# A new order of tasks, PSUM banks and engines in an eight-core decoder layer

### Which function is being tuned?

```python
n = layernorm(x)                                   # part 1: binding attention in the Fourier domain
q, k, v = (unit(n @ W.T + b) for W, b in ...)      # unit: every Fourier coefficient divided by its magnitude
s = cumsum(ifft(fft(k) * fft(v)), axis=rows)
x = x + ifft(fft(s) * conj(fft(q)))

Qp = layernorm(x) @ Wq + bq                        # part 2: cross attention, 16 heads of 16
Kp = ctx @ Wk + bk
Vp = Kp @ Wv + bv
O = Qp + softmax(Qh @ Kh.T / 4) @ Vh               # by head
O = layernorm(O) * g0 + b0
O = O + gelu(O @ Wo + bo)
x = x + layernorm(O) * g1 + b1

h = layernorm(x)                                   # part 3: token mixing FFN
hp = h shifted down by one row
r = sigmoid((mu_r * h + (1 - mu_r) * hp) @ Wr.T)
k = (mu_k * h + (1 - mu_k) * hp) @ Wk.T
x = x + r * (relu(k) ** 2 @ Wv.T)
```

### What was edited?

The set of computed values stays the same, apart from the zero matmuls. Every engine's list gets another order, the banks are dealt anew, and some tasks move: among others `h_norm(0)`, `kv_imag(0)`, `kv_imag(1)`, `bind(0)`, `bind(1)`, `g_imag(0)` from VectorE to GpSimd; `unit(0..2)`, `bound_low(0)`, `bound_low(1)`, `kv_real(0)`, `c_low(0)`, `q_low(0)`, `g_real(2)` and `weight_low(1)`, `weight_low(3)` from GpSimd to VectorE; `h2_norm(0)` and `h3_norm(1)` from VectorE to ScalarE; `y_sum(1)`, `y_sum(2)` from GpSimd to VectorE. The zero matmuls go from 110 to 68. Semaphore `w_lo` becomes one per weight, `neg_done` is merged into `var_done` and `wv_halved` into `w_hi`. The diff, cut to its core:

```diff
...
 
 
 BANK = {
-    "fold": (4, 5, 2),
-    "turn_h": (1, 5, 6, 0),
-    "spec_q": (7, 5, 6, 7),
-    "cumsum": (2, 2, 5, 2),
-    "turn_g": (7, 0, 7, 3),
-    "inverse": (3, 7, 2, 3),
...
+    "spec_q": (2, 0, 5, 0),
+    "cumsum": (0, 2, 0, 6),
+    "turn_g": (6, 7, 1, 6),
+    "inverse": (1, 1, 7, 2),
+    "turn_h2": (5, 5, 5, 0),
+    "proj_q": (5, 2, 2, 3),
+    "turn_q": (0, 7, 3, 4),
+    "proj_k": (4, 1, 4, 5),
...
             load_aw(0)
             load_consts()
+            load_x(0)
             load_aw(1)
-            load_raw(0)
-            load_raw(1)
             load_c(0)
             load_aw(2)
+            load_raw(0)
+            load_x(1)
             load_x(2)
+            load_raw(1)
             load_raw(2)
-            load_x(1)
+            load_rows()
+            load_c(1)
+            load_raw(3)
             load_x(3)
-            load_raw(3)
-            load_c(1)
             load_c(2)
-            load_rows()
             store_k(0)
             stack_k(0)
+            store_k(1)
+            stack_k(1)
             store_q_hi(0)
-            store_k(1)
             store_q_lo(0)
             stack_q_hi(0)
+            load_c(3)
             stack_q_lo(0)
-            stack_k(1)
+            store_k(2)
+            stack_k(2)
             store_q_hi(1)
-            store_k(2)
             store_q_lo(1)
             stack_q_hi(1)
             stack_q_lo(1)
-            load_c(3)
             store_m(0)
+            store_q_lo(2)
+            store_k(3)
             stack_m(0)
             store_q_hi(2)
-            stack_k(2)
-            store_q_lo(2)
             stack_q_hi(2)
             stack_q_lo(2)
             store_m(1)
-            store_k(3)
-            stack_m(1)
             store_q_hi(3)
             store_q_lo(3)
+            stack_m(1)
+            load_ffn(0)
             stack_k(3)
             stack_q_hi(3)
             stack_q_lo(3)
-            load_ffn(0)
+            load_ffn(1)
             store_m(2)
-            load_ffn(1)
             load_ffn(2)
+            load_ffn(3)
             stack_m(2)
             store_m(3)
             stack_m(3)
-            load_ffn(3)
             store_y(0)
             store_y(1)
...
                 pe.wait_ge(k2_done, b + 1)
                 full_rows_times(bank(BANK["ffn_v"][b]), k2, wvf_sb, vf_mm)
 
             keep_warm(26, 0)
             fold(0)
+            keep_warm(8, 3)
             fold(1)
             turn_h(0)
-            proj_k(0)
             fold(2)
             spec_kv(0, 0)
             spec_kv(0, 1)
             spec_q(0)
+            proj_k(0)
             turn_h(1)
-            proj_k(1)
-            proj_v(0)
+            keep_warm(10, 5)
             spec_kv(1, 0)
             spec_kv(1, 1)
+            spec_q(1)
+            proj_k(1)
             turn_h(2)
-            spec_q(1)
-            keep_warm(15, 0)
             cumsum(0)
+            proj_v(0)
             spec_kv(2, 0)
+            turn_g(0)
             spec_kv(2, 1)
-            turn_g(0)
+            inverse(0)
             spec_q(2)
-            keep_warm(5, 2)
-            inverse(0)
+            proj_v(1)
             turn_h(3)
-            keep_warm(8, 4)
             cumsum(1)
-            keep_warm(6, 3)
+            keep_warm(6, 0)
+            turn_h2(0)
             spec_kv(3, 0)
-            turn_h2(0)
+            proj_q(0)
             spec_kv(3, 1)
             turn_g(1)
-            proj_q(0)
+            spec_q(3)
             inverse(1)
             cumsum(2)
+            keep_warm(5, 3)
             turn_q(0)
-            spec_q(3)
-            proj_v(1)
+            proj_k(2)
+            keep_warm(8, 3)
             turn_g(2)
-            proj_k(2)
+            keep_warm(5, 3)
             turn_h2(1)
+            max_scores(0, 0)
             inverse(2)
             proj_q(1)
-            max_scores(0, 0)
             max_scores(0, 1)
-            keep_warm(8, 0)
             max_scores(0, 2)
+            proj_v(2)
             max_scores(0, 3)
-            keep_warm(2, 6)
+            turn_q(1)
             max_scores(0, 4)
-            proj_v(2)
-            keep_warm(3, 2)
+            cumsum(3)
+            turn_h2(2)
             max_scores(0, 5)
-            turn_h2(2)
             max_scores(0, 6)
-            keep_warm(5, 3)
             max_scores(0, 7)
-            turn_q(1)
-            keep_warm(4, 6)
-            cumsum(3)
-            keep_warm(5, 4)
+            proj_k(3)
+            proj_q(2)
+            turn_g(3)
+            turn_m(0)
             max_scores(1, 0)
             max_scores(1, 1)
-            turn_m(0)
+            inverse(3)
             max_scores(1, 2)
-            proj_q(2)
             max_scores(1, 3)
-            turn_g(3)
+            turn_q(2)
+            exp_scores(0, 0)
+            exp_scores(0, 1)
+            exp_scores(0, 2)
             max_scores(1, 4)
-            proj_k(3)
+            turn_h2(3)
             max_scores(1, 5)
             max_scores(1, 6)
-            exp_scores(0, 0)
-            inverse(3)
-            exp_scores(0, 1)
-            exp_scores(0, 2)
+            attend(0, 0)
...
             weight_high(1)
-            h_high(0)
-            fold_high(1)
+            fold_high(2)
             weight_high(2)
-            k_high(0)
-            weight_high(3)
-            c_high(1)
-            fold_high(2)
             spec_kv_out(0, 0)
             spec_kv_out(0, 1)
+            weight_high(3)
             spec_q_out(0)
+            c_high(1)
             h_high(1)
             log_squares(0)
             magnitudes(0)
             log_magnitudes(0)
+            k_high(0)
+            inverses(0)
             spec_kv_out(1, 0)
-            inverses(0)
             spec_kv_out(1, 1)
             bound_high(0)
             spec_q_out(1)
+            c_high(2)
             h_high(2)
+            sums_out(0)
             log_squares(1)
-            sums_out(0)
             magnitudes(1)
+            k_high(1)
             log_magnitudes(1)
+            g_high(0)
+            inverses(1)
             spec_kv_out(2, 0)
-            inverses(1)
-            g_high(0)
             spec_kv_out(2, 1)
+            bound_high(1)
             spec_q_out(2)
-            bound_high(1)
+            h_high(3)
+            h2_norm(0)
+            sums_out(1)
             log_squares(2)
-            h_high(3)
+            h2_high(0)
             magnitudes(2)
-            sums_out(1)
             log_magnitudes(2)
...
+            row_sums_of(0)
             x_stats(0)
-            row_sums_of(0)
             x_moments(0)
             row_sums_of(1)
-            h_norm(v, 0)
+            row_sums_of(2)
             fold_low(0)
-            row_sums_of(2)
+            c_low(v, 0)
+            fold_low(1)
             h_low(0)
-            fold_low(1)
             x_stats(1)
             set_ident()
             x_moments(1)
-            k_low(0)
             fold_low(2)
+            weight_low(v, 1)
+            x_stats(2)
             h_norm(v, 1)
-            c_low(v, 1)
-            x_stats(2)
-            kv_imag(v, 0)
+            x_moments(2)
+            kv_real(v, 0)
             squares_added(0)
             h_low(1)
-            x_moments(2)
+            c_low(v, 1)
             x_stats(3)
+            weight_low(v, 3)
             kv_real_sum(v, 0)
+            log_kv(v, 0)
             h_norm(v, 2)
-            log_kv(v, 0)
-            v_out(0)
-            bind(v, 0)
+            x_moments(3)
+            k_low(0)
+            unit(v, 0)
             kv_real(v, 1)
+            bound_low(v, 0)
             squares_added(1)
+            kv_real_sum(v, 1)
             h_low(2)
-            x_moments(3)
-            kv_imag(v, 1)
             g_real(v, 0)
-            g_imag(v, 0)
-            kv_imag_sum(v, 1)
-            g_imag_sum(v, 0)
+            g_real_sum(v, 0)
+            k_low(1)
             log_kv(v, 1)
-            h_norm(v, 3)
-            bind(v, 1)
             g_low(0)
-            kv_real(v, 2)
-            squares_added(2)
+            unit(v, 1)
             residual(0)
             x1_stats(0)
             x1_moments(0)
+            h_norm(v, 3)
+            bound_low(v, 1)
+            kv_real(v, 2)
+            squares_added(2)
             h_low(3)
+            v_out(0)
+            kv_imag_sum(v, 2)
+            h2_low(0)
+            g_real(v, 1)
             kv_real_sum(v, 2)
-            h2_norm(0)
+            x1_plus_b1(v, 0)
             log_kv(v, 2)
-            g_real(v, 1)
-            g_imag_sum(v, 1)
-            h2_low(0)
-            k_low(1)
+            g_real_sum(v, 1)
+            c_low(v, 2)
+            q_low(v, 0)
+            v_out(1)
             g_low(1)
-            x1_plus_b1(v, 0)
+            unit(v, 2)
             bound_low(v, 2)
+            kv_real(v, 3)
+            squares_added(3)
             residual(1)
-            c_low(v, 2)
+            kv_real_sum(v, 3)
             x1_stats(1)
```

(227 more changed lines are left out.)

152 lines of the change are left out of this document (72 added, 80 removed), and 16 rows, old and new, of tables (N_PAIR, T_PAIR).

### What did one profiled run look like?

How to read it: one execution, slowest core, us unless ns; L and a number is a source line. 1 busy time by engine, 2 the same in 40 slices (tenths; PEclk the granted TensorE clock), 3 DMA queues, 4 the chain that set the end, 5 groups by cost and what they waited for, 6 DMA issues and landing times.

```text
span 198.9 us, 3628 instructions; the slowest of 8 cores (193.7 to 198.9 us)
## 1 busy us (share of the span) xinstructions
PE 165.6 (83%) x1218; PEld 127.2 (64%) x1218; DVE 153.4 (77%) x321; ACT 118.5 (60%) x183; POOL 105.8 (53%) x161
## 2 busy tenths in 40 slices
PE   8299989398689868849984999399989999789991
PEld 5279977287469756638843856266657557577880
DVE  0479998889989899856972588279888988998662
ACT  2046777394878665524484579537997995633330
POOL 3066495749586879983172010340482476855231
PEclk9859999979999999975997599889999999999999
DMA  6894247000005997740792359803020000000022
GB/s 133 256 259 132 78 144 152 0 0 2 2 3 211 134 155 242 139 75 20 182 215 30 125 160 216 211 16 113 0 62 13 2 3 0 2 0 0 0 105 105
DMA packets 16393, 18.38 MB, mean 92 GB/s; under 512 B 1528, under 2 KB 13560, under 8 KB 16376
## 3 DMA queue, kind: packets, MB, share of 16 engines
q1 hardware_dynamic: 16376, 18.17, 37.7%
HBM read 12.72 MB, written 5.44 MB: 91 GB/s over the span
## 4 chain that ended last, share of the span: by engine, by line
PE 33%; DVE 21%; DMA 15%; ACT 8%; issue 8%; POOL 7%; SPq 4%; DVEq 0%; ACTq 0%; POOLq 0%
DMA q_stack<-q_scratch 8%; PE banks L630 7%; DMA q_scratch<-q_parts 5%; PE banks L750 5%; PE banks L621 4%; PE banks L650 4%; SPq L473 3%; DMA ident_sb<-in_squares 3%; PE banks L790 2%; ACT probs L1180 2%; PE banks L837 2%; PE banks L773 2%; DVE mag L1457 2%; DVE mag L1456 2%; DVE h_sb L1636 1%
## 5 line engine op out<-in xcount | busy, mean ns | idle before, releaser
L1509 DVE TENSOR_REDUCE neg_max<-banks 128x4 f32<-128x1024 f32 x32 | 37.7, 1218 | 17.0 <-PE banks L750 16.8
L1180 ACT ACTIVATE probs<-banks 128x1024 f32<-128x1024 f32 x32 | 31.4, 1026 | 4.5 <-PE banks L773 4.3
L750 PE MATMUL banks<-k_stack,q_stack 48*128 48x256 f32 x128 | 16.1, 357 | 9.4 <-DMA q_stack<-q_scratch 8.8
L750 PEld LDWEIGHTS banks<-k_stack,q_stack 48*128 48x128 f32 x128 | 10.9, 221 | 14.2 <-DMA q_stack<-q_scratch 9.5
L790 PE MATMUL banks<-probs,v_sb 128*32 128x256 f32 x256 | 18.0, 400 | 0.5 <-ACT probs L1180 0.4
L639 PE MATMUL banks<-still 128*128 128x256 bf16 x110 | 16.9, 301 | 1.8 <-DVE still L1397 1.0
L669 PE MATMUL banks<-wf,hT 128*128 128x512 f32 x48 | 14.0, 444 | 3.7 <-DVE hT L1447 3.7
L773 PE MATMUL banks<-q_stack,k_stack 51*128 51x256 f32 x128 | 14.1, 317 | 0.7 <-ACT probs L1180 0.4
L639 PEld LDWEIGHTS banks<-still 128*128 128x128 bf16 x110 | 10.9, 108 | 5.1 <-DVE x L1466 1.0
L669 PEld LDWEIGHTS banks<-wf,hT 128*128 128x128 f32 x48 | 9.9, 214 | 6.4 <-issue 4.3
L1908 POOL TENSOR_TENSOR kv_odd<-kv_odd,eps_sb 128x2 f32<-128x2 f32 x12 | 3.1, 256 | 19.8 <-DVE kv_odd L1539 19.8
(11 more groups left out here) (190 smaller groups left out, 453.4 us busy)
## 6 DMA issues: line engine op xcount, KB each, us to landing
q_stack<-q_scratch SPq DMA_DIRECT2D x24, 128.0 KB, 4.9
k_scratch<-k_parts SPq DMA_DIRECT2D x4, 512.0 KB, 4.2
k_stack<-k_scratch SPq DMA_DIRECT2D x8, 256.0 KB, 4.9
q_scratch<-q_parts SPq DMA_DIRECT2D x8, 256.0 KB, 2.8
x_sb<-in_x SPq DMA_DIRECT2D x4, 256.0 KB, 8.5
cT<-in_ctx SPq DMA_DIRECT2D x4, 256.0 KB, 4.3
k_stack<-k_scratch SPq DMA_DIRECT2D x8, 128.0 KB, 4.0
out_rows<-x_sb SPq DMA_DIRECT2D x4, 256.0 KB, 2.1
```

The lines of the kernel that those rows point to most:

```text
L750: last = pe.matmul(to[:, 512 * c + s * S:512 * c + (s + 1) * S], q_stack[here, b % R, j, s * P:(s + 1) * P], k_stack[here, b % R, j], star ...
L1180: act.activation(probs[:, 2 * (j % 4):2 * (j % 4) + 2].rearrange("p h s n -> p (h s n)"), pairs[T_PAIR[b][j]][:], ACT.Exp, scale=SOFTMAX_S ...
L1509: v.tensor_reduce(neg_max[:, b % R, :, 2 * j:2 * j + 2].rearrange("p s c -> p c s"), pairs[N_PAIR[b][j]][:].rearrange("p (c s n) -> p c s ...
```

### What were the times without the change?

| | before |
|---|---|
| median of 3 runs | 201.97 us |
| profiled execution, span of the slowest core (3) | 198.9 us |
| spans of the 8 cores | 193.7 to 198.9 us |
| mean granted clock of the 8 cores | 0.923 to 0.969 |
| PE busy | 165.6 us (83%), 1218 matmuls |
| VectorE (DVE) busy | 153.4 us (77%), 321 instructions |
| ScalarE (ACT) busy | 118.5 us (60%), 183 instructions |
| GpSimd (POOL) busy | 105.8 us (53%), 161 instructions |
| moved by DMA | 18.38 MB |
| chain that ended last | PE 33%, DVE 21%, DMA 15%, ACT 8%, issue 8%, POOL 7% |

### What did the forecast say?

The prediction took a chain through the first batches, paced by when each batch's q is written out and stacked, to bound the kernel. Sum: 202 - 3 (earlier batch 0) - 5 (middle) + 3 (dense part) = 197 us, range 190 to 204 us.

### Did it help?

Faster: a run takes 5.2% less time than it did.

The changed kernel takes 190.25 us, the median of 4 runs (189.95 to 191.61), beside 202.38 us for the kernel before (4 runs, 200.5 to 205.87). The ratio is 0.948, with a 95% interval of 0.941 to 0.956. By the medians that is 12.1 us less, by the ratio some 10.5 us; 5 had been forecast.

The account below looks back on a forecast made before the run.

Parts of the forecast that it names:

- not one busy engine but the chain through the first batches bounds the kernel: From 80 to 120 us: no engine sets the pace, but the time at which each batch's q is written out and stacked.
- residual(0) comes earlier on VectorE: VectorE's list before residual(0): about 16 us of work out and 10 us in.
- 3 us from an earlier batch 0: Ahead of the first scores: VectorE's shorter list starts batch 0's scores some 3 us earlier.
- 6 us net: VectorE before residual(0): estimated work dropped or deferred, about 16 us, less work taken on, 10 us.
- half of the lead would be lost again on the way to the scores: Between residual(0) and batch 0's scores: h2_low(0) stands behind more work and gives half of 6 us back.
- 5 us in the middle: On PE, turn_q(1) behind four score pairs instead of eight, turn_q(2) before the first exponentials: 5 of 16.6 us waits saved.
- 3 us given back in the dense part: From 140 us on, engines are dense and the final FFN chain keeps its order: 3 of 8 us lost.
- The dropped zero matmuls: On PE, 110 to 68 dummy matmuls, 12.6 us, mostly in idle time: counted as nothing.
- The feared blocking in SyncE's queue: One late k blocks q; batches 1 and 2 some 5 us later, 207 us; chance 0.18 for slower by over 2%.

### Why was the prediction right in its direction and too small in its size?

The forecast was 197 us, in a range of 190 to 204 us, with faster as the likeliest outcome; 190.25 us was measured, at the edge of that range.

**What the change gained by.** The main cause is the new head of the kernel, everything up to the first score matmuls. With the new head alone the kernel took 196.97 us beside 203.48 (ratio 0.963, 0.945 to 0.981); with the new order behind the first scores alone, 203.05 us (0.992, 0.985 to 0.999). Inside the head the traces place the gain on batch 0, whose residual comes at 39.4 instead of 50.4 us on the profiled cores, in five steps. Its inverse magnitudes come 4.4 us earlier (3.0 of it at the first matmuls on wf, by the medians). The sums' matmuls end 0.3 us sooner after them. ScalarE reads the sums at once, where it had waited 2.9 us, because `sums_out(0)` stood behind `log_squares(1)` of the next batch; with one memset of GpSimd moved in the kernel before, this wait fell to 1.2 us. The way to the end of `inverse(0)` is 1.3 us shorter. And VectorE takes the residual at once, where 2.0 us went to `squares_added(2)` ahead of it. All of these waits are gone in the kernel with the new head alone too; none but the memset's share was removed by itself.

The order pays in full only together with the new split of the small Fourier-domain tasks between VectorE and GpSimd. With 28 tasks of the head put back on their old engines, in an otherwise changed kernel, the ratio rose from 0.948 to 0.989; with only five of them put back, `unit` of batches 0 to 2 and `bound_low` of 0 and 1, to 0.970. In both, batch 0 took 8.3 to 8.6 us from the start of the inverse to the end of the sums' matmuls, where the changed kernel takes 5.2. But the kernel before, with its own order on the old engines, took 5.6, so on this stretch the old split by itself was not what was slow. One such task does cost GpSimd more: `bound_low` took it 1331 ns on average in the kernel before, and VectorE 682 ns. The Trainium skill, GPSIMD Engine Reference, section on engine selection, calls GpSimd about 2 times slower than VectorE for elementwise operations with two inputs; the trace agrees.

**Right: not one busy engine but the chain through the first batches bounds the kernel, and residual(0) comes earlier on VectorE.** The residual of batch 0 came 11 us earlier, and `squares_added(2)`, which the prediction named as work taken from ahead of it, had held it for 2.0 us.

**Too small: 3 us from an earlier batch 0, as half of "6 us net" on VectorE.** The flow of the scores began 5.1 us earlier, and the residual 11 us. The sum priced VectorE's list by mean durations. Three things were not in it. First, a wait in another engine's list, the 2.9 us of ScalarE's `sums_out(0)` behind `log_squares(1)`. Secondly, the durations themselves were no properties of the instructions: the two halves of `squares_added` took 1519 and 1003 ns on average beside GpSimd's work and 946 and 174 ns after the change. Moving one memset of GpSimd in the kernel before removed a stall of 2.44 us on five of eight cores and gave a ratio of 0.987 (0.975 to 0.999). Thirdly, the start: the first matmuls on wf came 3.0 us earlier after the change. What the start is worth at the end was not measured: with a part of it alone they came 0.9 us earlier, the ratio was 0.989 (0.978 to 0.999), and the first scores did not move. That half of the lead would be lost again on the way to the scores came true in size (10.1 us at the residual by the medians, 5.1 at the flow of the scores), but not by way of `h2_low(0)`, which began at 47.90 us, 0.04 us after the high part it needs (core 2). 3.0 us of it are `inverse(2)` and `proj_q(1)`, now between the first scores, and from the residual to the high part of q it took 2.2 us longer, as much as the estimate below for a single GpSimd instruction of 2.91 us.

**Too large: 5 us in the middle, from turn_q(1) and turn_q(2) brought forward.** From the flow of the scores to the last `exp_scores` matmul the kernel became 2.0 us faster. The maxima's wait for scores fell from 16.6 to 14.1 us, 2.5 us. The whole new order behind the first scores was worth 0.85% by itself and, with intervals that overlap, 1.5 points on top of the new head; `turn_q` was not tried alone.

**Wrong: 3 us given back in the dense part.** None was: the lead was 7.1 us at the last matmuls of `exp_scores` and 9.0 us at the end of the profiled spans, 1.9 us more. So the sum of 3 + 5 - 3 = 5 us stands against 5.1 + 2.0 + 1.9 = 9.0 us in the profiles. Two of the three terms were too low and one too high, so their errors in part cancelled; the measured time lies 0.25 us inside the range.

**The dropped zero matmuls** were counted as nothing. The kernel before ran 5 to 17 of them per core from 80 to 100 us, the changed one none, and there the granted clock fell from 0.83 to 0.66 on the two profiled cores. Whether the one follows from the other, and what it costs, was not tried. The feared blocking in SyncE's queue did not show: PE's waits for q_stack fell from 8.8 to 4.8 us.

**Open:** what each of the five steps is worth by itself at the end; the new split in the old order; how the other 23 moved tasks share the remaining 1.9 points; and whether another order would serve the old split better.

### What carries over to other kernels?

When two engines share elementwise work, price a task by the engine that it stands on and by what it delays there, and fit order and split together: this order was worth 5.2% with its own split and 1.1% (-0.3 to 2.5%) with the old one. Look first at the chain of the first batch: here most of the gain came from there, and the new order behind it bought little. Look through every in-order list for a task of the early batch that stands behind a wait of a later one. When a duration is several times its shortest in the same trace, look whether an instruction of another engine ends with it.

### What did the runs show of the hardware?

VectorE's `tensor_scalar` on 12 elements per partition in SBUF took 0.17 us alone, 0.70 beside a two-input GpSimd operation and 2.44 with GpSimd's memset of 2048 elements behind it, ending with that memset (38.79 and 38.75 us); the `hT` operation behind it on VectorE (36.96 us, 1.83 us) ended at the same 38.79. The Trainium skill, SBUF — State Buffer, section "Who interferes with whom", describes such a block: VectorE in a 2-port mode and GpSimd contend for a shared pair of ports, whoever issues first holds it for the whole instruction, and the other blocks. The trace agrees that one blocks the other here: moving the memset alone made the stall vanish on all eight cores. In the order it differs: L1457 is on record from 36.35 us and the memset from 36.95, yet the memset, right behind another GpSimd instruction, was through first. That L1457 ran in a 2-port mode is not shown by the trace.

It goes the other way too. In the changed kernel `inv_std(0, 1)` of GpSimd, on two elements, takes 2.90 to 2.91 us on all eight cores, while VectorE runs one operation with inputs in SBUF after another. The same instruction takes 0.69 to 1.27 us at its seven other places, and 0.75 to 0.77 us at this place in the kernel with the five tasks put back. GpSimd's instruction (core 2), then VectorE's beside it:

```profile
41.63 2.91 POOL L1877 TENSOR_TENSOR rstd<-var_eps,half_neg 128x2 f32<-128x2 f32 x1
```

```profile
41.74 0.69 DVE L351 TENSOR_TENSOR bound_parts<-bound,bound_parts 128x512 fp32r<-128x512 f32 x1
42.34 0.42 DVE L320 TENSOR_TENSOR kv<-spec 128x258 f32<-128x258 f32 x1
42.67 0.42 DVE L321 TENSOR_TENSOR kv_odd<-spec 128x254 f32<-128x254 f32 x1
43.01 0.95 DVE L1449 SCALAR_TENSOR_TENSOR mag<-sq 128x762 f32<-128x762 f32 x1
43.87 0.19 DVE L1450 TENSOR_SCALAR mag<-sq 128x12 f32<-128x12 f32 x1
```

It lies on batch 0's chain. An estimate from these rows (2.91 less some 0.7 us) puts 2.2 us of the head on it; taking it away by itself was not tried.
